# The gate of a routed block, carried as a 513th value of each gathered row

### What does this kernel compute?

```python
def _L0_ffn_ref(x, Wr, br, W1, b1, W2, b2):        # x: (4, 1024, 256), E = 8, H = 512
    ...
    tokens = x.reshape(-1, d)
    logits = tokens @ Wr + br
    probs = jax.nn.softmax(logits, axis=-1)
    expert = jnp.argmax(probs, axis=-1)
    max_prob = jnp.take_along_axis(probs, expert[:, None], axis=-1)
    h = jax.nn.relu(jnp.einsum('td,edh->teh', tokens, W1) + b1[None])
    y = jnp.einsum('teh,ehd->ted', h, W2) + b2[None]
    out = jnp.take_along_axis(y, expert[:, None, None], axis=1)[:, 0, :]
    return (out * max_prob).reshape(x.shape)
...
x = x + 0.5 * _L0_ffn_ref(_layernorm(x), ...)
x = x + _L0_attn_ref(_layernorm(x), ...)
x = x + 0.5 * _L0_ffn_ref(_layernorm(x), ...)
```

### What was edited?

In the second layer, the gate is stored to the DRAM tensor `both_tok` as a 513th value of each token's row, and each slot's gather brings it along. The split of the gate into three parts, the products of marks with the parts, the second matmul per step and the copy and two additions that made `slot_gate` are dropped. The ring of gathered rows takes four rows of `x` each in place of two. SyncE issues the store of the gate after the last store of `x` and waits for it.

```diff
+GATE = 2 * D
+BOTH = GATE + 1
...
-            at_block, at_gate = (
-                xn_all[:, u * SEQ_BLOCKS:(u + 1) * SEQ_BLOCKS, :].rearrange("p j d -> p (j d)").bitcast(BF16)
-                [:, 0:BLOCKS * MARKS * SLOT_BLOCKS].rearrange("p (i m s) -> p i m s", m=MARKS, s=SLOT_BLOCKS)
-                for u in range(XN_RING))
+            at_block = xn_all[:, 0:SEQ_BLOCKS, :].rearrange("p j d -> p (j d)").bitcast(BF16)[
+                :, 0:BLOCKS * MARKS * SLOT_BLOCKS].rearrange("p (i m s) -> p i m s", m=MARKS, s=SLOT_BLOCKS)
...
                 store_x(sp, k, B - 1)
+                sp.wait_ge(gate_made, 1)
+                sp.dma_start(k.both_rows[:, :, GATE:GATE + 1].rearrange("i p a -> p (i a)"),
+                             k.gate[:], allow_slow_non_contiguous=True).then_inc(gate_stored, 16)
+                sp.wait_ge(gate_stored, 16)
                 sp.wait_ge(rest_in, 16 * 2 * E)
...
             if not first:
-                ordered(nc.vector.tensor_copy(gate_part[0][:], k.gate[:]))
-                ordered(nc.vector.tensor_tensor(gate_left[:], k.gate[:], gate_part[0][:], ALU.subtract))
-                ordered(nc.vector.tensor_copy(gate_part[1][:], gate_left[:]))
-                ordered(nc.vector.tensor_tensor(gate_part[2][:], gate_left[:], gate_part[1][:], ALU.subtract))
+                dve.sem_inc(gate_made, 1)
...
-            if not first:
-                for n in range(3):
-                    nc.vector.tensor_tensor(at_gate[:, :, n, :], at_block[:, :, 0, :],
-                                            gate_part[n][:].unsqueeze(2).broadcast_to([P, BLOCKS, SLOT_BLOCKS]),
-                                            ALU.mult)
...
-            if not first:
-                ordered(nc.vector.tensor_copy(k.slot_gate[:], slots_ps[:, 3, :]))
-                for n in (4, 5):
-                    ordered(nc.vector.tensor_tensor(k.slot_gate[:], k.slot_gate[:], slots_ps[:, n, :], ALU.add))
...
-                                        start=(j == 0), stop=(j == BLOCKS - 1), skip_group_check=not first)
-                if not first:
-                    last = nc.tensor.matmul(slots_ps[:, MARKS:, :], at_row[:, j, :], at_gate[:, j, :, :],
-                                            start=False, stop=(j == BLOCKS - 1), skip_group_check=True)
+                                        start=(j == 0), stop=(j == BLOCKS - 1))
...
-            x_rows = [k.x[:, 2 * u:2 * u + 2, :].rearrange("p a d -> p (a d)") for u in range(RING)]
+            x_rows = [k.x[:, 4 * u:4 * u + 4, :].rearrange("p a d -> p (a d)")[:, 0:BOTH] for u in range(RING)]
...
-                nc.vector.scalar_tensor_tensor(y_rows[n % Y_RING][:], y_part[:], k.slot_gate[:, bass.ds(j, 1)],
+                nc.vector.scalar_tensor_tensor(y_rows[n % Y_RING][:], y_part[:], x_rows[n % RING][:, GATE:GATE + 1],
                                                x_rows[n % RING][:, D:2 * D], ALU.mult, ALU.add).then_inc(y_copied, 1)
...
-    k.both_tok = nc.dram_tensor("both_tok", (N_TOK, 2 * D), F32).ap()
+    k.both_tok = nc.dram_tensor("both_tok", (N_TOK, BOTH), F32).ap()
```

More of the change, by code:

```diff
@@ L176, in route @@
         unused = sb("unused", [P, SLOT_BLOCKS])
-        gate_left = sb("gate_left", [P, BLOCKS])
-        gate_part = [sb(f"gate_part{n}", [P, BLOCKS], BF16) for n in range(3)]
         slot_f = sb("slot_f", [P, SLOT_BLOCKS])
@@ L217, in route @@
         count_ps = ps("count_ps", [P, 2, E, BLOCKS])
-        slots_ps = ps("slots_ps", [P, 2 * MARKS, SLOT_BLOCKS])
+        slots_ps = ps("slots_ps", [P, MARKS, SLOT_BLOCKS])
         b1_ps = ps("b1_ps", [P, E * KH])
@@ L244, in route @@
         rest_in = None if first else sem("rest_in")
+        gate_made = None if first else sem("gate_made")
+        gate_stored = None if first else sem("gate_stored")
         rounded = sem("rounded") if first else None
@@ L607, in mixture @@
         k.w2_rest = ctx.enter_context(nc.sbuf_tensor(f"w2_rest_{layer}", [P, E * KH, D], F32R))
-        k.slot_gate = ctx.enter_context(nc.sbuf_tensor(f"slot_gate_{layer}", [P, SLOT_BLOCKS], F32))
         route(nc, k, layer)
```

### What does the profiler show before the change?

One profiled execution on the slowest core, in us unless ns is written; L12 is line 12 of the kernel. 1 busy time (PEld: TensorE's weight loads), 2 busy tenths in 40 slices (PEclk: granted clock), 3 DMA queues, 4 the chain that ended last, 5 costly groups with the idle time before them and its releaser, 6 DMA issues. The chain is left out here.

```text
span 1130.5 us, 21573 instructions
## 1 busy us (share of the span) xinstructions
PE 943.0 (83%) x6191; PEld 570.5 (50%) x6192; DVE 843.5 (75%) x2181; ACT 569.0 (50%) x993; POOL 367.1 (32%) x529
## 2 busy tenths in 40 slices
PE   4516999945888499999999999999999872599995
PEld 2305888944765233334433344334433341589995
DVE  6794677737999678886888678887885087588885
ACT  3522444423554346665666666665667731144442
POOL 1753455532442112222122112222122201255552
PEclk9657999986999799999999999999999986799998
DMA  8726522213794795454255456543110067333330
GB/s 298 224 73 228 215 75 73 73 47 101 256 302 186 186 149 77 76 77 57 42 111 73 61 75 114 77 77 50 28 57 21 1 221 263 112 106 111 103 102 17
DMA packets 86242, 129.95 MB, mean 115 GB/s; under 512 B 11245, under 2 KB 53263, under 8 KB 85904
## 3 DMA queue, kind: packets, MB, share of 16 engines
q1 hardware_dynamic: 76592, 104.24, 37.5%
q0 software_dynamic: 8736, 24.66, 7.0%
q10 hardware_dynamic: 832, 0.02, 0.0%
HBM read 77.24 MB, written 52.17 MB: 114 GB/s over the span
## 5 line engine op out<-in xcount | busy, mean ns | idle before, releaser
L1562 ACT ACTIVATE p_v<-s_ps 128x1024 f32<-128x1024 f32 (+3 forms) x384 | 300.7, 815 | 163.2 <-PE s_ps L1712 161.2
L974 DVE TENSOR_REDUCE top_scores<-side 128x1 f32<-128x512 f32 (+2 forms) x330 | 211.2, 681 | 52.9 <-PE side L964 31.1
L959 PE MATMUL side<-k,q 96*128 96x512 bf16 (+2 forms) x720 | 207.8, 332 | 10.4 <-DMA k<-k_parts 7.7
L1712 PE MATMUL s_ps<-q,k 99*128 99x512 bf16 (+3 forms) x768 | 189.6, 329 | 10.0 <-DMA q<-top_rows 5.5
L1695 PE MATMUL sum_ps<-p_v,v 128*32 128x512 f32 (+3 forms) x1536 | 165.5, 503 | 2.0 <-POOL p_v L1514 1.9
L1606 DVE CUSTOM_DVE_ANT_0 side<-side,wide_mask 128x384 f32<-128x384 f32 (+1 forms) x240 | 145.1, 643 | 29.0 <-PE side L959 28.9
L1514 POOL TENSOR_SCALAR_AFFINE_SELECT p_v<-p_v 128x256 f32<-128x256 f32 x256 | 102.5, 406 | 187.2 <-ACT p_v L1562 186.1
L959 PEld LDWEIGHTS side<-k,q 96*128 96x128 bf16 x720 | 61.9, 97 | 167.6 <-issue 81.7
L733 ACT CAST h_high<-h_cols 128x256 fp32r<-128x256 f32 x156 | 63.5, 407 | 129.3 <-DVE h_cols L799 121.3
L799 DVE TENSOR_SCALAR h_cols<-h_cols_ps,b_t 128x128 f32<-128x128 f32 x312 | 87.9, 344 | 34.5 <-PE h_cols_ps L868 34.2
L1712 PEld LDWEIGHTS s_ps<-q,k 99*128 99x128 bf16 x768 | 71.8, 99 | 70.8 <-ACT p_v L1562 21.1
(11 more groups left out here) (211 smaller groups left out, 1739.3 us busy)
## 6 DMA issues: line engine op xcount, KB each, us to landing
q<-q_parts SPq DMA_DIRECT2D x96, 128.0 KB, 4.6
k<-k_parts SPq DMA_DIRECT2D x96, 128.0 KB, 7.3
raw<-in_L_ffn_W_dram SPq DMA_DIRECT2D x32, 256.0 KB, 3.1
w_rest_saved<-w_rest SPq DMA_DIRECT2D x16, 512.0 KB, 13.5
v_rows<-p_v SPq DMA_DIRECT2D x16, 512.0 KB, 8.0
v<-v_rows SPq DMA_DIRECT2D x16, 512.0 KB, 9.1
w_rest<-w_rest_saved SPq DMA_DIRECT2D x16, 512.0 KB, 5.7
q_parts<-p_parts SPq DMA_DIRECT2D x8, 768.0 KB, 3.5
```

The source lines that it names most:

```text
L959: last = nc.tensor.matmul(bank[:, m * keys:(m + 1) * keys], q[0:LANES, hd, i * P:(i + 1) * P], kk[0:LANES, hd, h * HALF:h * HALF + keys], ...
L974: return nc.vector.reduce_max(k.top[:, h, hd:hd + len(pieces), i], bank[:, 0:len(pieces) * keys].rearrange("q (m n) -> q m n", n=keys), AX_X)
L1562: nc.scalar.activation(probs[t % 2][:, p, :, 0:n], s_ps[p][:, :, 0:n], ACT.Exp).then_inc(probs_made[p], 1)
L1712: last = nc.tensor.matmul(s_ps[p][:, a, 0:n], kk[G % GROUPS][:, p * 2 + a, j * P:(j + 1) * P], q[G % GROUPS][:, p * 2 + a, first:first + n ...
```

### What were the times without the change?

| | us |
| --- | --- |
| median of 3 runs | 1130.76 |
| lowest and highest run | 1130.36, 1134.85 |
| the profiled execution, its own time | 1132.22 |
| the profiled execution, span in the trace | 1130.5 |
| TensorE busy in the span | 943.0 |
| VectorE busy in the span | 843.5 |

### Faster or slower?

The edit cost 0.72% of the run time.

| | before | with the change |
| --- | --- | --- |
| median of 8 runs, us | 1131.04 | 1139.01 |
| lowest and highest run, us | 1128.53, 1134.85 | 1137.95, 1145.05 |
| span of the profiled execution, us | 1130.5 | 1137.1 |
| VectorE through with the second routing, us | 971.23 | 965.35 |
| first gather of `experts` starts, us | 972.40 | 977.63 |

The change makes the kernel slower: the ratio of the times is 1.0072, with a 95% interval of 1.0054 to 1.009. Of the 6.6 us between the two spans, 5.2 us are there when the first gather of the second layer starts.

The account below looks back on a forecast made before the run. VectorE was taken to bound the second layer's routing: 6.2 + 0.6 + 0.8 = 7.6 us saved, less half a microsecond or so for the gate store, from 1131.04 to 1,124.0 us; range 1,121.5 to 1,134.0.

Parts of the forecast that it names:

- The routing of the second layer is bound by VectorE, and the dropped work is worth 7.6 us.: Second layer's routing: marks start 6.2 us earlier, sums save 0.6, gate-splitting steps 0.8; routing through at 963.6, not 971.2 us.
- The queue is free at 954.8 us, when the last store of `x` has landed.: End of second routing: last store of `x`, issued at 943.32, lands 11.5 us later; the gate store queues behind it.
- 4,096 writes of four bytes cost 7.2 us and 2 us for the report.: Gate store ending the second routing: 2.4 us at 9.3 ns per packet, tripled by guess to 7.2; ends at 964.
- The wider gather stays near 4.1 us.: Second layer's gathers after the routing: fetching 2,052 bytes for 2,048 leaves each near 4.1 us.
- The strongest way to a slower kernel: a store that lands at 982, and 1,142 us.: Gate store: at 100 ns per four-byte write, lands 11 us behind the old end; slower by over 0.5% had chance 0.23.

### Why was the prediction wrong?

The main cause of the loss is the row pitch (the distance from the start of one row to the next) of 2,052 bytes that the 513th value gives `both_tok`: it makes both the stores of rows into it and the new store of four-byte values slow, and the routing can't end before they have landed. With 252 or 256 bytes of padding per row and nothing else of the change undone, the kernel took 1129.36 and 1129.11 us, ratios of 0.9955 (interval 0.9937 to 0.9972) and 0.9954 (0.9936 to 0.9972) to the kernel before, where the change as made has 1.0072. The slow rows alone don't make the loss: with the pitch kept at 2,052 bytes but the 513th value stored long before the routing, the last store of `x` landed as late as with the change (968.0 us), and the kernel was still faster than before (1129.22 us, ratio 0.9963, interval 0.9944 to 0.9982). It takes the slow store of the new values behind them, which lands 8.8 us after `x`.

- *The routing of the second layer is bound by VectorE, and the dropped work is worth 7.6 us.* The bound was right for the kernel before. VectorE came through 5.9 us earlier (965.35 for 971.23), or 6.2 us counted from the start of the routing, which ran 0.36 us later in this trace: 1.4 us less than summed. Two terms were off. The dropped products had a mean of 2.09 us only since one of them took 3.53 us beside GpSimd's product of marks (3.54 us); the other two took 1.45. Now the comparison in its place is held up: the four comparisons took 6.70 us where they took 4.62, the longest 3.30 us, the others about 1.2. That wait of 2.1 us was moved and not removed. Against it, VectorE had waited 0.7 us for the last of the slot products on TensorE, and with half of them dropped that wait went too, which the sum left out.
- *The queue is free at 954.8 us, when the last store of `x` has landed.* This is the step that failed. It took the landing time of before, 11.5 us, for a store whose rows had moved to a new pitch. The store took 23.8 us and landed at 967.8. The stores of the normalized rows ahead of it took a median of 10.6 us, and 3.7 before; with rows 2,304 bytes apart they took 3.5. With rows at 2,052 bytes and no gate behind them they took 11.8, so the pitch does it without the gate.
- *4,096 writes of four bytes cost 7.2 us and 2 us for the report.* This term was mis-sized, again by the pitch. The price per packet was read from two small loads, `wr` and `br`, which write nothing to DRAM; tripled, it was enough at 2,304 bytes, where the store was in 5.7 us after the rows in front of it. At 2,052 it took 19.0 us by itself on nearly idle engines, and in the changed kernel it landed at 976.6 instead of the forecast 964.
- *The wider gather stays near 4.1 us.* It did: 4.2 us for the first eight, and a median of 3.4 us over all 39, as before.
- *The strongest way to a slower kernel: a store that lands at 982, and 1,142 us.* The outcome came near those numbers (976.6 and 1,139.01), but that is in part luck: the prediction put the whole delay on the four-byte writes, 27 us from a queue free at 954.8, while the rows kept the queue 13 us longer and the gate landed 8.8 us after them. It gave a slower kernel a chance of 0.23.

The landing of the gate explains 5.2 of the 6.6 us between the two traces. The other 1.4 us come after the first gather: from there to the end the kernel after took 159.5 us, the one before 158.1. A lower clock after a longer idle time of TensorE doesn't account for it. TensorE had been idle for 16.8 us where it was idle for 6.5, and the clock granted in the 10 us from the first gather on was 0.50, the level of 1.2 GHz, where before it was 0.71 and 0.61 in their two halves. But with the store of the gate on ScalarE's queue TensorE had been idle for 25.7 us, the clock was 0.50 and 0.63 in those halves, and the rest took 158.1 us all the same. What goes with the difference is the load of `b2`. In the traces of the two kernels and four variants the rest took 157.8 to 158.1 us where that load landed 13.9 to 15.1 us after the first gather (before: 15.1), and 159.3 to 161.2 us where it landed 16.1 to 16.6 us after it (with the change: 16.1). That this load is the cause, and what delays it, was not tested.

How the memory makes this spacing slow remains open. The whole rows of 1,024 bytes were fast at a pitch of 2,048 (3.7 us) and slow at 2,052 (10.6), while the four-byte writes were slow at 2,052 and seem slow at 2,048. Only four pitches were tried, one of them just past a power of two, and with the pitch the size of the tensor changed as well, so that its place in memory was not held fixed.

### What carries over to other kernels?

A value appended to each row of a DRAM tensor changes the address of every row: price not only the new bytes but all stores into the tensor again, and look at the landing times of stores that the edit doesn't touch. A pitch just past a power of two was the bad one here; padding each row by 252 bytes, 12% more per gather, brought the landing of the new store from 976.6 to 961.2 us. And when work is taken from VectorE, look for the operation beside a long one of GpSimd: its wait goes to the next operation.

### What did the runs show of the hardware?

- Stores of 512 KB in rows of 1,024 bytes landed in a median of 3.7 us at a row pitch of 2,048 bytes, 10.6 at 2,052, 3.5 at 2,304 and 5.1 at 2,308.
- A store of 4,096 values of four bytes landed in 19.0 us alone at a pitch of 2,052 bytes, and in 9.2 and 10.2 us with a row transfer in front at 2,308 and 2,304. Two such stores together, at 2,052 and 2,048 bytes, took 52 us.
- The issue of this store by SyncE took 8.57 us where the rows ahead of it landed 19.5 us later, 1.92 us where they landed 9.3 us later (2,308 bytes), 0.37 us where they landed 7.0 us later (2,304), and 0.59 us on nearly idle engines. In these runs it was no fixed price for 4,096 pieces, and longest with most left in the queue.
- Two slow stores from two queues at once delayed each other: 39.3 and 37.2 us, where one after the other took 23.8 and 28.3, and the second of these already included the wait for the first.
